# The two one-head attention stages of a four-layer kernel: the fourth score block and its maximum are moved forward, the layer norm's means get two places, and the gate's logits move behind the second mixing

## What was changed

- In both one-head stages TensorE issues the fourth score block of a sequence right behind the second `turn`, ahead of the first `mix`; ScalarE takes its `exp` ahead of the copy for the gate (or for the heads); VectorE takes its `row_max` ahead of `new_statistics`.
- The gate's logits product stands behind the second `mix` instead of ahead of the third `turn`; on VectorE `choice` is split into `logits` and `choice`, and both stand behind the second `final` instead of ahead of it.
- `mv`, the means and variances of the first layer norm, has two places by the parity of the sequence; `statistics` waits for the normalised rows of one sequence earlier than it did.

```diff
...
 
         stats = sb("stats", [P, T, 6])
         stats2 = sb("stats2", [P, T, 6])
-        mv = sb("mv", [P, T, 2])
+        mv = sb("mv", [P, 2, T, 2])
         mv2 = sb("mv2", [P, T, 2])
         var_eps = sb("var_eps", [P, T])
         var2 = sb("var2", [P, T])
...
                 ins = nc.vector.bn_stats(stats[:, t, :], xt(it * T + t))
             lines["vector"](ins)
             for t in range(T):
-                ins = nc.vector.bn_aggr(mv[:, t, :], stats[:, t, :])
+                ins = nc.vector.bn_aggr(mv[:, it % 2, t, :], stats[:, t, :])
             ins.then_inc(s["stats"], 1)
 
         def normalised(p, s, b, dst, mean, var_e, r):
...
                 turn(it, 0, first)
                 scores(it, 2)
                 turn(it, 1, first)
+                scores(it, 3)
                 mix(it, 0, first)
                 if gated and it >= 2:
                     gate_turn(it - 2)
...
                         head_turn()
                     else:
                         head_product(HEAD_TURNS[it + 1])
-                scores(it, 3)
                 if not last:
                     transposes(it + 1, first)
+                turn(it, 2, False)
+                mix(it, 1, first)
                 if gated and it >= 2:
                     gate_logits(it - 2)
-                turn(it, 2, False)
-                mix(it, 1, first)
                 turn(it, 3, False)
                 if not last:
                     queries_keys(it + 1, False)
...
                 nc.scalar.copy(vv[:, :, :], bank3(3, T, D)).then_inc(s["v"], 1)
                 exp(it, 2, first)
                 turned(it, 1, first)
+                exp(it, 3, first)
                 if gated and it >= 2:
                     gate_turned(it - 2)
                 elif not gated and it + 1 in HEAD_TURNS:
                     head_copy(HEAD_TURNS[it + 1])
-                exp(it, 3, first)
                 if not last:
                     x_copy(it + 1)
                 turned(it, 2, first)
...
             gated = mask is not None
             then = lines["vector"]
 
-            def choice(b):
+            def logits(b):
 
                 part = slice(b * T, (b + 1) * T)
-                rev = R("rev0").unsqueeze(1).broadcast_to([P, T, E0])
                 v.wait_ge(GL["lg_ps"], b + 1)
                 nc.vector.tensor_tensor(lg[:, b % 2, :, :], bank3(3, T, E0), R("bg0").rearrange("p (t e) -> p t e", t=T),
                                         ALU.add).then_inc(GL["lg"], 1)
...
                 then(nc.vector.tensor_reduce(one["lmax"][:, part], lg[:, b % 2, :, :], AX, ALU.max))
                 nc.vector.tensor_tensor(wide[3][:, b % 2, :, :], lg[:, b % 2, :, :], bcast(one["lmax"][:, part], E0), ALU.subtract
                                         ).then_inc(GL["lsh"], 1)
+
+            def choice(b):
+
+                part = slice(b * T, (b + 1) * T)
+                rev = R("rev0").unsqueeze(1).broadcast_to([P, T, E0])
                 then(nc.vector.tensor_tensor(wide[0][:, b % 2, :, :], lg[:, b % 2, :, :], bcast(one["lmax"][:, part], E0),
                                              ALU.is_equal))
                 then(nc.vector.tensor_tensor(wide[1][:, b % 2, :, :], wide[0][:, b % 2, :, :], rev, ALU.mult))
...
                                                scalar=rinv[:, t:t + 1], in1=xt(it * T + t),
                                                op0=ALU.mult, op1=ALU.add).then_inc(s["x_out"], 1)
 
-            def statistics(it, start=False):
+            def statistics(it):
 
                 if gated:
                     v.wait_ge(s["x_loaded"], 16 * (it + 1))
                 else:
                     take(it)
-                if not start:
-                    v.wait_ge(s["xn"], it)
+                if it >= 1:
+                    v.wait_ge(s["stats"], it)
+                if it >= 2:
+                    v.wait_ge(s["xn"], it - 1)
                 ln_stats(v, s, it)
 
             def new_statistics(it):
...
                 if more:
                     statistics(it + 2)
                 row_max(it, 2)
+                row_max(it, 3)
                 if not first:
                     new_statistics(it - 1)
-                row_max(it, 3)
                 inverses(it, 0)
                 final(it, 0)
+                final(it, 1)
                 if gated and it >= 2:
+                    logits(it - 2)
                     choice(it - 2)
-                final(it, 1)
 
             if gated:
                 nc.vector.memset(ohs[:, 0, :], 0.0).then_inc(GL["ohs"], 1)
-            statistics(0, True)
+            statistics(0)
             if not gated:
                 v.wait_ge(s["rstd"], 1)
                 v.wait_ge(s["stats"], 1)
                 for t in range(T):
-                    ins = nc.vector.tensor_scalar(xn[:, t, :], xt(t), mv[:, t, 0:1], rstd[:, t:t + 1],
+                    ins = nc.vector.tensor_scalar(xn[:, t, :], xt(t), mv[:, 0, t, 0:1], rstd[:, t:t + 1],
                                                   ALU.subtract, ALU.mult)
                 ins.then_inc(s["xn"], 1)
             statistics(1)
...
                     ins = nc.vector.tensor_scalar(xt(i, s_all), xt(i), mv2[:, t, 0:1], rstd2[:, t:t + 1],
                                                   ALU.subtract, ALU.mult)
                 ins.then_inc(GL["xn"], 1)
+                logits(B - 2)
                 choice(B - 2)
                 place(B - 2)
+                logits(B - 1)
                 choice(B - 1)
                 place(B - 1)
 
...
                 p.wait_ge(s["stats"], it + 1)
                 if not first:
                     p.wait_ge(s["xT_ps"], it)
-                lines["gpsimd"](nc.gpsimd.tensor_tensor(var_eps[:, :], mv[:, :, 1], eps[:, 0:T], ALU.add))
-                normalised(p, s, it, xn[:, :, :], mv[:, :, 0:1], var_eps[:, :], rstd[:, :])
+                lines["gpsimd"](nc.gpsimd.tensor_tensor(var_eps[:, :], mv[:, it % 2, :, 1], eps[:, 0:T], ALU.add))
+                normalised(p, s, it, xn[:, :, :], mv[:, it % 2, :, 0:1], var_eps[:, :], rstd[:, :])
 
             def gate_rows(b):
 
...
                     p.wait_ge(X0[f"st{slot}"], 16 * (E0 // NX))
                 collect(0)
                 p.wait_ge(s["stats"], 1)
-                lines["gpsimd"](nc.gpsimd.tensor_tensor(var_eps[:, :], mv[:, :, 1], eps[:, 0:T], ALU.add))
+                lines["gpsimd"](nc.gpsimd.tensor_tensor(var_eps[:, :], mv[:, 0, :, 1], eps[:, 0:T], ALU.add))
                 nc.gpsimd.tensor_tensor(rstd[:, :], var_eps[:, :], neg_half[:, 0:T], ALU.pow).then_inc(s["rstd"], 1)
                 collect(1)
                 for it in range(B):
```

## The computation

```python
def reference(...):
    ...
    x = L0_attn_x                                # (8, 512, 128) float32
    x = x + _L0_attn_ref(_layernorm(x), ...)     # one head: softmax(gauss * (Q K^T)/sqrt(128)) V Wo + bo
    x = x + _L0_ffn_ref(_layernorm(x), ...)      # 16 experts of 256 places, each row to its best expert
    x = x + _L1_attn_ref(_layernorm(x), ...)     # one head: softmax(q k^T / sqrt(128)) v
    x = x + _L1_ffn_ref(_layernorm(x), ...)      # 16 heads of 8, layer norm, 4 experts, layer norm
    return x
```

## The kernel as it stood

| what | value |
|---|---|
| median of 3 runs | 833.59 us (833.42 to 836.03) |
| profiled execution: its time, its span | 834.74 us, 832.9 us |
| TensorE busy | 695.4 us, 83% of the span |
| VectorE busy | 583.5 us, 70% |
| ScalarE busy | 491.5 us, 59% |
| GpSimd busy | 389.5 us, 47% |
| row maxima of the two one-head stages (L583) | 64, 683 ns each, from 19.7 to 335.5 us |

### Its profile

One profiled execution on the slowest core, in us unless ns is written; L12 is line 12 of the kernel. 1 busy time (PEld: TensorE's weight loads), 2 busy tenths in 40 slices (PEclk: granted clock), 3 DMA queues, 4 the chain that ended last, 5 costly groups with the idle time before them and its releaser, 6 DMA issues.

```text
span 832.9 us, 15733 instructions
## 1 busy us (share of the span) xinstructions
PE 695.4 (83%) x5688; PEld 417.1 (50%) x5688; DVE 583.5 (70%) x1338; ACT 491.5 (59%) x1071; POOL 389.5 (47%) x419
## 2 busy tenths in 40 slices
PE   4999887399659999699999999898989898089980
PEld 2766666299626777333434343333324233078870
DVE  3568777133245764889999999799989992437772
ACT  1544543133115656179898979788888887056650
POOL 4455776600168746240434328260736151217774
PEclk9999998599959999779999999899999999589995
DMA  4899000168311002003030305020412020268850
GB/s 166 335 422 392 14 23 23 40 182 236 107 33 28 14 8 51 7 14 64 21 59 17 62 8 116 14 64 15 98 31 59 25 53 27 66 210 231 235 160 21
DMA packets 82157, 78.11 MB, mean 94 GB/s; under 512 B 54805, under 2 KB 72334, under 8 KB 79648
## 3 DMA queue, kind: packets, MB, share of 16 engines
q1 hardware_dynamic: 76992, 66.22, 27.8%
q0 software_dynamic: 4800, 9.82, 4.0%
q10 hardware_dynamic: 288, 1.06, 0.4%
HBM read 33.95 MB, written 31.68 MB: 79 GB/s over the span
## 4 chain that ended last, share of the span: by engine, by line
PE 42%; DVE 26%; issue 12%; POOL 11%; ACT 5%; DMA 3%; POOLq 0%; SPq 0%; ACTq 0%; DVEq 0%
DVE qrows L1116 18%; PE psum L366 6%; PE psum L982 5%; PE psum L389 5%; PE psum L802 4%; PE psum L814 3%; PE psum L968 3%; ACT shared L1069 2%; POOL out L1540 2%; PE psum L376 2%; POOL slots L1325 2%; PE psum L1005 2%; PE psum L321 1%; PE psum L353 1%; PE psum L327 1%
## 5 line engine op out<-in xcount | busy, mean ns | idle before, releaser
L1116 DVE TENSOR_REDUCE qrows<-psum 128x2 f16<-128x1024 f32 x256 | 296.4, 1221 | 13.4 <-PE psum L957 12.3
L1069 ACT ACTIVATE shared<-psum 128x512 f32<-128x512 f32 x512 | 269.0, 602 | 48.0 <-PE psum L968 44.9
L982 PE MATMUL psum<-shared,vh 128*32 128x256 f32 x2048 | 165.2, 403 | 0.0
L968 PE MATMUL psum<-qs,ks 32*128 32x512 f16 x512 | 144.6, 396 | 8.6 <-ACT shared L1069 7.2
L957 PE MATMUL psum<-ks,qs 32*128 32x512 f16 x512 | 103.6, 405 | 11.9 <-DVE qrows L1116 10.9
L968 PEld LDWEIGHTS psum<-qs,ks 32*128 32x128 f16 x512 | 41.6, 91 | 117.4 <-ACT shared L1069 75.7
L483 ACT ACTIVATE pr<-psum,nmax 128x512 f32<-128x512 f32 x64 | 44.0, 687 | 83.4 <-DVE nmax L583 82.1
L1287 POOL TENSOR_TENSOR qT<-qT,r_all 128x512 f32<-128x512 f32 x7 | 8.9, 1272 | 149.3 <-ACT qT L1075 149.3
L389 PEld LDWEIGHTS psum<-vv,pr 128*128 128x128 f32 x512 | 64.3, 192 | 16.3 <-issue 14.4
L982 PEld LDWEIGHTS psum<-shared,vh 128*32 128x32 f32 x2048 | 43.3, 110 | 56.2 <-issue 40.7
L389 PE MATMUL psum<-vv,pr 128*128 128x128 f32 x512 | 68.8, 278 | 0.0
(11 more groups left out here) (231 smaller groups left out, 1249.5 us busy)
## 6 DMA issues: line engine op xcount, KB each, us to landing
shared<-experts SPq DMA_DIRECT2D x35, 578.0 KB, 4.6
slots<-rg SPq DMA_DIRECT2D x17, 1040.0 KB, 26.8
rg<-slots SPq DMA_DIRECT2D x19, 260.0 KB, 3.2
x_rows<-x SPq DMA_DIRECT2D x8, 256.0 KB, 2.8
slots<-rg SPq DMA_DIRECT2D x2, 1024.0 KB, 6.3
rg<-slots SPq DMA_DIRECT2D x16, 128.0 KB, 2.5
expert_rows<-yo SPq DMA_DIRECT2D x16, 128.0 KB, 4.3
slots<-x_rows,slot_all POOLq DMA_INDIRECT x64, 2.2
```

Source lines behind the costliest of these rows:

```text
L968: nc.tensor.matmul(x, ks[rows, n // G % 2, n % G, c, :], qs2[rows, n % 2, :], start=True, stop=True).then_inc(s["t_full"], 1)
L982: ins = nc.tensor.matmul(MIX[32 * j:32 * j + 32, part], vh[:, n // G % 2, at:at + 32], ptm[:, m % 4, j, part], start=(n % 2 == 0 and c == ...
L1069: ins = nc.scalar.activation(ptm[:, m % 4, k % 4, :], x, ACT.Exp, scale=SCALE_H)
L1116: return nc.vector.tensor_reduce(qrows[:, n // G % 2, n % G, t, 32 * j + 24:32 * j + 57:32], pair, AX, ALU.max, negate=True)
```

## A guess before measuring

It took a chain through VectorE to bind the gated stage (logits, choice, second final, key product, key copy): 0.5 to 0.6 us net in five sequences, about 3 us, plus 0 to 0.1 in eight ungated; 830.4 us, range 827.3 to 833.2.

## On the chip

Faster: a run takes 0.85% less time than it did.

The changed kernel takes 827.04 us (median; 826.72 to 828.44), the kernel before 834.02 us beside it. The ratio is 0.9915, with a 95% interval of 0.9898 to 0.9933: about 7 us faster.

A forecast was written before the change was run, and what follows sets the result against it.

The forecast's parts named there:

- The wait of the statistics is off the path: VectorE, first layer norm: the second place for the means removes a wait counted as off the path, with no gain.
- The key product runs under the choice: Gated stage: key copy follows the choice directly, 1.48 us out; logits 0.9 us later; net 0.5 to 0.6 us a sequence.
- All else in the sequence stays as it was: Gated sequence: the net of 0.5 to 0.6 us had no step for a change in `place`.
- The fourth block only reorders a full TensorE in the ungated stage: Ungated stage: taking the fourth score earlier only reorders a full engine, 0 to 0.1 us for each of eight sequences.
- The way to a slower kernel: Gated stage: logits over 1.5 us later make the key copy late; 0.6 us lost in five sequences gives 836.6 us.

## Looking back

### Why the prediction was too small

The main cause of the 7 us is two parts of the change together: the gate's logits and choice behind the second mixing and the second `final`, and the second place for means and variances. With these two, and the fourth score block left as it was, the kernel takes 0.9913 (0.9892 to 0.9935) of the time before, as with the whole change (0.9915), and five gated sequences (from the third to the eighth key copy) go from 79.36 to 72.57 us. Either alone gives much less: 0.9959 for the move of the gate's logits and choice, 0.9994 for the two places. TensorE's granted clock was 1.00 in all five sequences before, with the whole change, with the gate's move alone and with the two parts together, so these four do not differ by the clock.

The step of the prediction that failed is the second place, put at nothing because the wait that it removes was counted as off the path. It was worth 3.0 us in five gated sequences alone, as much as the whole forecast.

- **The wait of the statistics is off the path: wrong, and the step that failed.** VectorE's `statistics` writes the means that GpSimd's `norm` reads, and with one place waits until `norm` has its rows. In the steady gated sequences of the old order it arrived late enough not to wait. With the gate's logits and choice moved and nothing else, VectorE came earlier and waited 1.27 us in two of five sequences, and these took 16.57 and 16.45 us, hardly less than before (16.78 and 16.63). Adding the second place took 3.0 us more off the five (75.61 to 72.57), all of it in these two, which then took 14.72 and 15.23 us. In the ungated stage the wait was on the path already: 1.00 us in the trace before, and 0.97 us gained with the two places alone.
- **The key product runs under the choice: right, and of the size forecast.** TensorE's product for the keys of the next sequence no longer waits for the choice, so VectorE's copy of it follows the choice at once. The prediction took 1.48 us out of a sequence for it and put back 0.9 us for the later logits. The traces show 1.56 and 0.68. That the gate's move alone came near the 3 us forecast for it (79.36 to 75.61 us) is partly luck: two sequences gained 0.2 us and three gained 0.8 to 1.5, where the forecast had 0.5 to 0.6 in each.
- **All else in the sequence stays as it was: wrong too.** `place`, the part of VectorE's work that finds each row's place, fell from 3.57 to 2.52 us up to the fourth `final`, and the choice grew from 3.09 to 3.50. Both come from small VectorE instructions that last until a wide GpSimd instruction ends: a comparison of 128x4 numbers took 0.91 us beside GpSimd's subtraction of 1.04 us, and 0.17 us with `norm` held back. The change shifted `norm` from the start of `place` (0.05 us behind it) to 1.1 us behind it. Holding `norm` back until the fourth `final`, with the two places but no move of the gate or the scores, brought `place` to 2.09 us, the two steady sequences from 16.78 and 16.63 us to 15.79 and 15.64, and all five from 79.36 to 77.54: the collision costs time on the path. The Trainium skill, page "SBUF — State Buffer", section "Who interferes with whom", says that a VectorE instruction with two SBUF inputs contends with a GpSimd instruction that reads SBUF, and one in a two-port mode with GpSimd in general, while on this chip a reduction never does. The trace agrees as to the reduction: the one in the choice (L541 of the kernel before) kept its 0.22 us beside a GpSimd sum of 1.26 us, between two instructions with two SBUF inputs that took 0.95 and 0.94.
- **The fourth block only reorders a full TensorE in the ungated stage: mis-sized.** It was put at 0 to 0.1 us a sequence; adding it to the two places shortened seven sequences from 85.77 to 84.10 us, 0.24 us each on average. In one sequence with a full TensorE the gain came from gaps that shrank by 0.05 to 0.12 us; the largest gain, 0.6 us, came in one where TensorE had been idle for 0.67 us. What the fourth block does in the gated stage was not summed by itself: without it five gated sequences take 72.57 us, with it 74.68. The two cancel, and this part of the change can't be seen in the whole time.
- **The way to a slower kernel**, logits over 1.5 us late, did not come: they were 0.68 us late in three of the five sequences and 1.1 and 1.3 in the others. The fourth block's order can do harm without its partners, though: with the gate's move but one place for the means the ratio was 0.9986 (0.9970 to 1.0002), so nearly the whole gain was lost, in most executions together with a lower granted clock.

How much of the gain of the two main parts is the collision and how much the overlap can't be split into a sum: each shifts the engines against each other, and so changes the other. The 2.1 us that the fourth block's order costs the gated stage lie in the choice: over the five sequences it takes 18.12 us with it and 15.89 without. The way from the third exponential to the logits is 0.38 us longer, and that from the key copy to the third exponential 0.49 shorter. The choice is longer because more of its small instructions fall beside GpSimd's wide ones: in the last of the five sequences two took 1.04 and 1.30 us, where without the fourth block's part one took 1.32 and the next 0.21.

### What to carry to other kernels

When an instruction's mean duration hides copies of very different length, set each beside what the other engines do at that moment: a small instruction that took 0.91 us instead of 0.17 and ended with another engine's wide one was held by it here, without any idle time in the profile. When an order on the critical engine changes, follow every wait of that engine that had only a little slack, since a wait off the path can come onto it when the engine arrives earlier, as the wait of 1.27 us did here; and test the parts of a combined change one left out at a time, since here no part alone gave the gain and one of three could have been left out.

### What the runs showed that was not expected

- VectorE's small two-input and comparison instructions grew from 0.16 to 0.23 us to as much as 1.3 us beside GpSimd's 128x512 subtractions, products and sums. Beside GpSimd's power of 128x4 numbers, whose record is as long (1.04 us), the same kinds kept 0.16 to 0.23 us. So the length of GpSimd's record alone does not tell which instruction is held.
- With the gate's move and the fourth block's but one place, TensorE's granted clock fell to a mean of 0.57 over 7.95 us right after 2.05 us in which TensorE was busy for 0.02 us; with the fourth block's move and the two places it fell to 0.60 over 8.40 us after 2.20 us of nothing. The levels are 2.4 and 1.2 GHz, so most of these stretches was at the lower one. The length of the wait does not tell by itself whether this follows: in the kernel before, a wait of 1.81 us at the same place was followed by a clock of 1.00, and with the two places alone a wait of 1.82 us there was followed by 1.29 us at 1.00 and then 5.03 us at a mean of 0.66. In the first of these cases a wait of 1.82 us on VectorE came ahead of it all, and the sequence took 18.88 us, 3.6 us more than with the whole change (15.25).
